# TensorE runs matmuls whose results nobody reads, in the first layer's prologue and around the quantised, wide self-attention and mixture layers

### What is the reference?

```python
x = x + _L0_xattn_ref(ctx_768, _layernorm(x), mask, ...)   # cross-attention, 2 heads of 64, RMS-normalised q and k
x = x + _L0_attn_ref(_layernorm(x), ...)                   # cosine "attention" to 512 learned keys
x = x + _L0_ffn_ref(_layernorm(x), ...)                    # the quantised layer
x = x + _L1_xattn_ref(_layernorm(x), ctx_768, ...)         # cross-attention, 16 heads of 64
x = x + _L1_attn_ref(_layernorm(x), ...)                   # wide causal self-attention, 16 heads of 64
x = x + _L1_ffn_ref(_layernorm(x), ...)                    # mixture: silu(x@Wg) * (x@Wu) @ Wd, summed over 8 experts
x = x + _L2_xattn_ref(_layernorm(x), ctx_768, ...)         # cross-attention, 16 heads of 64
...                                                        # L2 self and ffn, L3 cross, self and routed mixture

def _L0_ffn_ref(x, clip_x, clip_down, w_gate, w_up, w_down):
    xq = _act_fake_quant(x, clip_x[0])         # scale from the maximum of |x| over all of x
    gate = jnp.einsum('bsh,ih->bsi', xq, _weight_fake_quant(w_gate))
    up = jnp.einsum('bsh,ih->bsi', xq, _weight_fake_quant(w_up))
    h = _act_fake_quant(jax.nn.silu(gate) * up, clip_down[0])   # again a maximum over all of h
    return jnp.einsum('bsi,hi->bsh', h, _weight_fake_quant(w_down))
```

### Which lines change?

A helper `fill` issues n bf16 matmuls of 512 columns over the own context (96 rows of contraction, 128 output rows) into a PSUM bank that holds nothing of use at that point. It is called at eight places: the quantised layer (8 before the second maximum, 4 after it, 4 at the end), the wide self-attention (3, 1, 1, 4) and the end of the mixture layer (8). In the first layer's prologue `fill_early` issues three f32 matmuls of 512 columns (the query projection over again, into another bank) twice: ahead of the two matmuls F and ahead of keys(0). In the quantised layer TensorE has two more waits, ahead of the first fill: for the low halves of the context and for the second silu. Nothing else differs.

```diff
--- before.py
+++ after.py
@@ -227,6 +227,12 @@
 
     g.pool_late, g.pool_own, g.load_own, g.load_small, g.setup = pool_late, pool_own, load_own, load_small, f
     return dict(sp=sp, pool=pool, dve=nothing, pe=nothing, act=act)
+
+
+def fill(g, n, bank):
+
+    for _ in range(n):
+        g.nc.tensor.matmul(g.ps[:, bank, :], g.cT_hi[0:DC, 0:P], g.cT_hi[0:DC, 0:BANK], start=True, stop=True)
 
 
 def table(g, name="natural_log_exp_and_others"):
@@ -715,12 +721,19 @@
         e.wait_ge(f["q_sq"].sem, f["q_sq"](1))
         t.matmul(g.ps[:, 3, :], g.blk, qsq, start=True, stop=True).then_inc(f["q_ss"].sem, 1)
         deviations_T(0)
+
+        def fill_early(n):
+            for _ in range(n):
+                t.matmul(g.ps[:, 0, :], W("WqT"), latT[:, :, 0:S], start=True, stop=True)
+
+        fill_early(3)
         e.wait_ge(f["q_ready"].sem, f["q_ready"](1))
         e.wait_ge(f["l0_w_act"].sem, f["l0_w_act"](1))
         for h in range(2):
             r = slice(64 * h, 64 * h + 64)
             i = t.matmul(g.ps[0:DC + 1, 2 + h, :], ak[r, :], qn[r, :], start=True, stop=True)
         i.then_inc(f["l0_F"].sem, 1)
+        fill_early(3)
         keys(0)
         for h in range(2):
             r = slice(64 * h, 64 * h + 64)
@@ -1213,13 +1226,18 @@
         for c in range(NI):
             m.matmul(g.ps[0:IC, c, :], wgT[:, IC * c:IC * c + IC], xiT, start=True, stop=True).then_inc(f["f0_gu"].sem, 1)
             m.matmul(g.ps[0:IC, 4 + c, :], wuT[:, IC * c:IC * c + IC], xiT, start=True, stop=True).then_inc(f["f0_gu"].sem, 1)
+        e.wait_ge(g.setup["late_consts"].sem, g.setup["late_consts"](1))
+        e.wait_ge(f["f0_silu"].sem, f["f0_silu"](2))
+        fill(g, 8, 0)
         gmh["pe"](e)
+        fill(g, 4, 0)
         e.wait_ge(f["f0_hi"].sem, f["f0_hi"](1))
         for c in range(NI):
             i = m.matmul(g.ps[:, 0, 0:S], wdT[0:IC, D * c:D * c + D], hi[:, c, :], start=c == 0, stop=c == NI - 1)
         i.then_inc(f["f0_y"].sem, 1)
         e.wait_ge(f["f0_yT"].sem, f["f0_yT"](1))
         m.transpose(g.ps[0:S, 7, 0:D], yT, g.ident).then_inc(f["f0_back"].sem, 1)
+        fill(g, 4, 1)
 
     def sp(e):
 
@@ -1650,7 +1668,9 @@
 
         for i in range(2):
             t.matmul(g.ps[:, 2 + i, :], g.xnT, wvT[:, BANK * i:BANK * i + BANK], start=True, stop=True).then_inc(f["b_v%d" % i].sem, 1)
+        fill(g, 3, 0)
         pe_T(e, f["b_P"])
+        fill(g, 1, 0)
         e.wait_ge(f["b_PT_sb"].sem, f["b_PT_sb"](1))
         e.wait_ge(f["b_v0_sb"].sem, f["b_v0_sb"](1))
         e.wait_ge(f["b_v1_sb"].sem, f["b_v1_sb"](1))
```

### What did one profiled run look like?

One profiled execution on the slowest core, in us unless ns is written; L12 is line 12 of the kernel. 1 busy time (PEld: TensorE's weight loads), 2 busy tenths in 40 slices (PEclk: granted clock), 3 DMA queues, 4 the chain that ended last, 5 costly groups with the idle time before them and its releaser, 6 DMA issues.

```text
span 563.2 us, 6842 instructions; the slowest of 8 cores (552.9 to 563.2 us)
## 1 busy us (share of the span) xinstructions
PE 376.2 (67%) x2478; PEld 293.7 (52%) x2478; DVE 361.2 (64%) x856; ACT 193.7 (34%) x375; POOL 180.2 (32%) x152
## 2 busy tenths in 40 slices
PE   0589698997824154399986769799984250481357
PEld 0279688887721141267765645468873120481334
DVE  4746987975789976546896632544564479916344
ACT  1233344442213753325551033245552141001422
POOL 5310344555508900013432029914442005211000
PEclk9856798997876555557998568759995565555559
DMA  8971133100030000299100000000006400000000
GB/s 217 306 236 48 48 93 94 49 3 0 1 92 1 0 1 0 83 353 335 79 2 1 0 1 2 0 1 1 1 1 246 176 0 0 1 0 0 0 2 3
DMA packets 5908, 34.84 MB, mean 62 GB/s; under 512 B 1249, under 2 KB 2066, under 8 KB 5106
## 3 DMA queue, kind: packets, MB, share of 16 engines
q1 hardware_dynamic: 5104, 34.26, 18.7%
q10 hardware_dynamic: 770, 0.13, 0.2%
HBM read 34.25 MB, written 0.03 MB: 61 GB/s over the span
## 4 chain that ended last, share of the span: by engine, by line
PE 52%; DVE 35%; issue 5%; ACT 4%; DMA 4%; DVEq 0%; ACTq 0%
PE banks L710 6%; PE banks L743 5%; DMA room<-room 3%; PE banks L1485 3%; DVE room L2345 3%; DVE room L2342 2%; PE banks L1506 2%; PE banks L1736 2%; PE banks L1522 2%; PE banks L1507 2%; PE banks L1508 2%; DVE room L529 2%; PE banks L1526 2%; PE banks L1523 2%; DVE st L249 1%
## 5 line engine op out<-in xcount | busy, mean ns | idle before, releaser
L1319 POOL TENSOR_TENSOR room<-room 128x768 bf16<-128x768 f32 (+1 forms) x24 | 40.7, 1696 | 122.1 <-ACT room L1358 99.7
L1381 DVE TENSOR_REDUCE room<-banks 128x1 f32<-128x512 f32 x64 | 35.2, 586 | 30.4 <-PE banks L1485 29.8
L1357 ACT ACTIVATE room<-banks 128x768 bf16<-128x768 f32 (+1 forms) x32 | 27.7, 866 | 44.5 <-PE banks L1508 42.8
L451 POOL TENSOR_TENSOR room<-room 128x1792 f32<-128x1792 f32 x7 | 23.5, 3358 | 56.6 <-ACT room L617 56.6
L710 PE MATMUL banks<-room 97*128 97x128 f32 x208 | 34.0, 338 | 4.8 <-DMA room<-room 3.7
L710 PEld LDWEIGHTS banks<-room 97*128 97x128 f32 x208 | 32.7, 249 | 6.3 <-issue 6.2
L1506 PE MATMUL banks<-room,ctxT_hi 97*128 97x256 bf16 x104 | 31.3, 301 | 1.0 <-issue 1.0
L1507 PE MATMUL banks<-room,ctxT_hi 96*128 96x256 bf16 x104 | 31.3, 301 | 0.0
L1508 PE MATMUL banks<-room,ctxT_lo 96*128 96x256 bf16 x104 | 31.1, 299 | 0.0
L1522 PE MATMUL banks<-room,ctx_hi 128*97 128x256 bf16 x104 | 26.7, 289 | 6.1 <-DVE room L1392 6.1
L522 DVE TENSOR_TENSOR room<-banks,room 128x1024 f32<-128x1024 f32 (+1 forms) x16 | 17.4, 1091 | 20.1 <-PE banks L743 13.9
(11 more groups left out here) (548 smaller groups left out, 990.6 us busy)
## 6 DMA issues: line engine op xcount, KB each, us to landing
room<-in_ctx_rows SPq DMA_DIRECT2D x10, 637.0 KB, 10.8
room<-in_moe SPq DMA_DIRECT2D x1, 6144.0 KB, 28.9
room<-in_ctx_T SPq DMA_DIRECT2D x9, 624.0 KB, 5.2
room<-in_moe SPq DMA_DIRECT2D x1, 4100.0 KB, 17.3
room<-in_l1s SPq DMA_DIRECT2D x1, 2048.0 KB, 9.5
room<-in_l1x SPq DMA_DIRECT2D x1, 1920.0 KB, 30.2
room<-in_l2x SPq DMA_DIRECT2D x1, 1920.0 KB, 33.1
room<-in_moe_b SPq DMA_DIRECT2D x1, 1024.0 KB, 19.3
```

The source lines that it names most:

```text
L1319: eng.tensor_tensor(pl[k % 3][:, 0:n, :], pf[k % 2][:, 0:n, :], ph[k % 3][:, 0:n, :], ALU.subtract).then_inc(sem, 1)
L1357: s.activation(ph[k % 3][:, 0:n, :], S_[k % 2][0:KP, 0:n, :], ACT.Exp).then_inc(f["x_ph"].sem, 1)
L1381: v.tensor_reduce(pm[:, u // 4, u % 4:u % 4 + 1], unit_bank(b, u)[:, 0:n], AX.X, ALU.max).then_inc(f["x_red"].sem, 1)
```

### How long did it take before?

| | |
|---|---|
| median of 3 runs | 565.12 us (565.01 to 565.96) |
| the profiled execution | 564.94 us, span of its slowest core (core 3) 563.2 us |
| spans of the cores 0 to 7 | 556.0, 561.9, 556.1, 563.2, 552.9, 556.8, 556.3, 558.9 us |
| mean granted TensorE clock of the cores 0 to 7 | 0.736, 0.733, 0.733, 0.724, 0.738, 0.739, 0.736, 0.728 |
| busy on core 3 | PE 376.2 us (67%), VectorE 361.2 (64%), ScalarE 193.7 (34%), GpSimd 180.2 (32%) |
| granted clock on core 3 in the wide cross-attentions | first, from 234.6 us: 0.50 up to 260 us, then 1.00; second, from 357.1 us: 0.50 from 360 to 380 us, then 1.00 |
| chain that ended last | PE 52%, VectorE 35%, issue 5%, ScalarE 4%, DMA 4% |

### What happened to the run time?

Faster: a run takes 1.0% less time than it did.

The changed kernel took 558.77, 560.45, 567.29 and 568.03 us (median 563.87) against 565.45 us (565.01 to 565.96) before. Two of its four executions were disturbed (whole groups of cores at a lower clock) and are left out of every comparison here; without them the ratio is 0.9896, 95% interval 0.9866 to 0.9927, which is about 559.6 us or 5.9 us less. The forecast was 551 us, in a range of 541 to 562.

The account below looks back on a forecast made before the run. Where the change acts, TensorE's own work, whose length hangs on the granted clock, was taken to set the pace. Prologue -5, quantised layer -2.5, self-attention -1.5 and mixture -4 summed to -13 to -14 us: likeliest 551 us, range 541 to 562.

Parts of the forecast that it names:

- the term to which the forecast gave the smallest weight: Self-attention: fills fit the 1.40 us wait; a clock held there is worth -3 us, at even chances: -1.5.
- The failed steps: Quantised layer: clock rises and holds into the cross-attention, -2.5 us; mixture: clock then stays at 1.00, -4 us.
- The prologue's 5 us: First layer: clock up by the second three early calls, keys(0) 1 to 2 us late, net -5 us.
- four groups of matmuls: First layer, stretch to 52 us: 2.7 us lost in each of four groups, VectorE and ScalarE leaving about half.
- Quantised layer: forecast 2.5 us: Eight calls, 3.4 us in a 3.71 us wait; clock held into the cross-attention -7 us, chance one third: -2.5.
- Mixture: forecast 4 us: Eight fills cover most of the 2.70 us wait; clock staying at 1.00 gives -8 us at even chances: -4.

### Why the prediction missed the size

The forecast was 13 to 14 us less, as a sum of four terms; measured were 5.9 us less (ratio 0.9896, 0.9866 to 0.9927). The direction was right, and the main cause of what was gained is the term to which the forecast gave the smallest weight. **The failed steps** are the two in which a clock raised or kept by fills was to last into a wide cross-attention (2.5 us by way of the quantised layer and 4 us by way of the mixture, 6.5 of the 13 to 14): it was down again before the first one began and 2.1 to 3.7 us into the second, and neither stage got shorter. The prologue's 5 us were too many as well, and the self-attention's 1.5 us too few.

**Main cause: the fills of the wide self-attention.** With those nine fills alone the kernel took 0.9913 of the time before (0.9882 to 0.9943), 4.9 us less. They ran in waits of 0.7 to 2.0 us, the first three right after four f32 matmuls of 512 columns, at whose end the clock had come up. Without them the clock fell 3.4 us after it rose and came back some way into the mixture; with them the self-attention took 22.1 instead of 24.3 us on every core and the mixture 18.3 to 19.7 instead of 20.9. The forecast said 3 us if the clock held, at even chances, so 1.5; it held through the self-attention on all eight cores and the two stages together got 3.3 to 4.7 us shorter. So this term was too small by its chance and, on five cores of eight, by its price. (With these fills alone the second cross-attention took back 1.1 us on those five, which leaves about 3.5 us by stages; the 4.9 us of the whole have an interval of 3.2 to 6.7.)

**Prologue: forecast 5 us; alone it showed no change, and at most about 2 us are likely.** The part forecast for the clock came about: it was up before the second three fills (2.87 us for six records), and keys(0) started 1 to 2 us late (1.4 from the slowest core of one kernel to that of the other, 0.9 on core 4) and ran in 3.20 us instead of 5.89. But the forecast let the clock stay up to 52 us, over four groups of matmuls (on core 3 three of 26 records and some short ones lay there). It fell between 33.8 and 41.7 us on all eight cores of the changed kernel, on the slowest one at 36.4 us, behind a wait of 1.92 us for ScalarE that stayed empty, and the scores and keys(1) ran at half clock there, as before. And the 24 us of half clock had been read off the one core that came up at 52.1 us; on the other seven the clock first came up for the first keys at 31.3 to 35.5 us. With these fills alone the ratio was 1.0002 (0.9961 to 1.0042), but in half of the executions behind it a pair of neighbouring cores had a mean granted clock near 0.71. The three others took 564.2 us in the mean against 566.2, and in the profiles the last core came through the 4.2 us wait for VectorE at about 60 us 1 to 4 us earlier than without the fills. So a gain of about 2 us in such executions is likely, not shown.

**Quantised layer: forecast 2.5 us (7 at a chance of one third), measured none.** The fills were nearly free, as forecast, but the eight were priced at half clock, at 3.4 us. Where the clock was already up they were over in 2.11 us and left 1.81 us of the wait open, and 3.4 us after its rise the clock was down, as without them. With the quantised and mixture fills alone the ratio was 0.9987 (0.9955 to 1.0019) and the first wide cross-attention took 77.4 to 79.6 us (77.1 to 79.6 before). Fills over 128 rows instead of 96 held the clock twice as long there on four cores of eight and still lost it before the cross-attention.

**Mixture: forecast 4 us (8 at even chances), measured nearly none.** The eight fills left 0.96 us of a wait of 2.70 us open, and behind it three waits of about 0.4 us among very short matmuls. The clock fell 2.1 to 3.7 us into the second cross-attention, which took 69.1 to 69.3 us, as before (69.0 to 69.9). Where the self-attention's fills alone had made the mixture shortest, this stage took 70.2 us, so the mixture's fills bring back about 0.9 us on such cores. The price of the clock in that stage was right: with twelve fills and two more in each of the three short waits the clock stayed at 2.4 GHz and it took 62.1 us on five of eight cores, 7 us less than before where 8 were forecast, and the kernel 0.9784 of the time before (0.9731 to 0.9836). What failed is that eight fills would be enough to hold it.

The Trainium skill, TensorE: Matmul & The Clock Gate, in the section "HAM oscillation — how this bites in real kernels", says that waits between bursts of matmuls let the clock fall, so that each next burst begins slow; its remedy is to order the loop so that TensorE has no such waits. This case agrees in the direction: with the waits at the second cross-attention's opening open the clock fell and the stage took 69 us, with them filled 62.1 us on five cores. The waits that the page describes are of 3 to 5 us, for a DMA; here a wait of 0.96 us and three of 0.4 us were enough, and the measurement decides.

Not settled: what brings the clock up early in the first wide cross-attention. It was down on every core when that stage began, in every kernel profiled, and neither fills ahead of it nor single fills in its waits brought it up earlier, except on one core of the kernel with 128-row fills in both places, where the stage took 73.1 us instead of 77 to 80; whether denser or longer fills would was not tried. Open too is what the prologue's fills are worth, and how much of the 7 us belongs to the four more fills behind the mixture and how much to those in the three short waits.

### What carries over to other kernels?

Filling a wait pays where the clock is already up and the filled stretch runs on into work that TensorE limits. Nine fills in the self-attention brought 4.9 us and left waits of 0.5 to 1.0 us open; twenty-four in places where a wait of 1.81 us, or one of 0.96 us and three of 0.4 us, stayed open brought nothing that could be measured. Count the fills for the full clock and not for half, and look at the next waits too. Ask how long a raised clock will last before multiplying: here it was 14 us or less for the slowest core's first stretch. Read the clock on all cores: how late it comes up differs from core to core, and the time is that of the slowest. Before calling a wait a floor, see whether it comes later on a late core; the 4.2 us wait of the first layer did, so it took nothing away. And check whether added work lowers the clock elsewhere, as the prologue's fills did.

### What did the runs show of the hardware?

- From one core to the next of the same execution of the kernel before, the clock's long stretch at 2.4 GHz in the first layer began at 31.3 us (core 4) or at 52.1 us (core 3), and the times up to the first wide cross-attention were 221.6 us on the first and 234.6 us on the second. From there to the end the cores agree within about 3 us.
- Bf16 matmuls mostly over 96 and 97 rows did not bring the clock up in 8 us of the second cross-attention (364 to 372 us on core 7 of the changed kernel, TensorE busy all of it, at 0.50), yet with the clock up the same stage kept it, and 96-row fills held it on five cores of eight. Nor did f32 matmuls, mostly over 97 and 98 rows, in 12 us of the first layer on core 3 of the kernel before (40 to 52 us, busy all of it, at 0.50); on core 4 the first such group had the clock up 3.8 us after its start.
- In the quantised layer fills of the same length over 128 rows kept the clock up for 6.8 us on four cores of eight in one kernel and on five of eight in another; on all 24 cores of the three profiled kernels with 96-row fills there it was 3.4 us.
- The granted clock has a third level. In the profiled executions of the two kernels with the most fills four cores each (2 to 5 in one, 4 to 7 in the other) had 0.81 in place of 1.00 from 24 to 25 us up to at most 185 us of the first layer, while the other four had 1.00 and ran the same program.
- Executions in which pairs of neighbouring cores (0 and 1, 2 and 3, and so on) had a lower mean clock than the rest came with the prologue's fills: 8 of 11 with these alone, 2 of 4 with the whole change, 7 of 10 and 9 of 12 with more fills added, against 2 of 69 in the kernels without them that were run beside these. That the low pairs of the first two kernels had 0.81 too was not traced. Over all four of its executions the median of the changed kernel is 563.87 us, 1.6 us below the 565.45 of the kernel before.
